# Graph layer with linear attention and routed experts: queries projected beside the values, mix results in two PSUM banks, additions signalled tile by tile, pair one-hots compared in PSUM, gate products on ScalarE

## What was changed

A query pair is now projected in turns 44 to 51, beside the values, after a turn's chunk 3 or 7 (in turn 51 also after its chunk 1), into PSUM bank 6; the values keep to bank 5 alone. The mix results come two to a turn in turns 53 to 59, alternating between banks 5 and 6. The variance and deviation of the mix are made in turn 60. Each mix addition signals by itself, and a router transpose waits for its own tiles. Experts 5 to 7 are loaded after the pairs are placed, since the one-hots of the pairs now lie where those weights go; two waits of VectorE for stores are gone. Those one-hots are compared against numbers in PSUM in place of SBUF, and the products with the gates are made by 50 activations of ScalarE instead of ten operations of GpSimd.

```diff
-    A_Q = A_MASK
+    Q_PER_TURN = (2, 1, 1, 2, 1, 2, 1, 3)
+    Q_TURN = [A_V + w for w, n in enumerate(Q_PER_TURN) for _ in range(n)]
+    A_MIX = A_MASK + 2
+    A_STD = A_MIX + (PAIRS - 1) // 2 + 1
...
     def mixed_in(u):
-        return [i for i in range(PAIRS) if A_Q + last_pair(min(2 * i + 1, T - 1) // GB) // 2 + 3 == u]
+        return [i for i in range(PAIRS) if A_MIX + i // 2 == u]
...
-        lane_hot = [norm_all[0:P, 0:T * L].rearrange("p (t q) -> p t q", q=L),
-                    norm_all[0:P, T * L:2 * T * L].rearrange("p (t q) -> p t q", q=L)]
-        block_hot = [accf[:, k * T * 2 * NBLK:(k + 1) * T * 2 * NBLK].rearrange("p (t f j) -> p t f j", f=2, j=NBLK)
-                     for k in range(2)]
+        hot_at = 5 * EB
+        lane_hot = [arena[0:P, hot_at + k * T * L:hot_at + (k + 1) * T * L].rearrange("p (t q) -> p t q", q=L)
+                    for k in range(2)]
...
-            sp.wait_ge(x1_ready, 1)
+            sp.wait_ge(x1_added, T)
...
-            load_expert(5)
-            loaded(2)
-            loaded(3)
...
-            load_expert(6)
-            load_expert(7)
-            for e in range(4, XP):
+            for e in range(2, 5):
+                loaded(e)
+            sp.wait_ge(pairs_placed, 1)
+            for e in range(5, XP):
+                load_expert(e)
+            for e in range(5, XP):
                 loaded(e)
...
-                    pool.wait_ge(pair_blocks_hot, k * len(pair_tiles) + n + 1)
+                    pool.wait_ge(pair_gated, T * k + at.stop)
...
-                    steps.link(pool.tensor_tensor(hot[:, :, 1, :], hot[:, :, 0, :],
-                                                  gate[:, k, at].unsqueeze(2).broadcast_to(shape), ALU.mult))
...
-            act.wait_ge(var_ready, 2)
-            act.activation(rstd, rstd, ACT.Sqrt).then_inc(std_ready, 1)
...
+            for k in range(2):
+                for n, at in enumerate(pair_tiles):
+                    act.wait_ge(pair_blocks_hot, k * len(pair_tiles) + n + 1)
+                    for t in range(at.start, at.stop):
+                        act.activation(block_hot[k][:, t, 1, :], block_hot[k][:, t, 0, :], ACT.Copy,
+                                       scale=gate[:, k, t:t + 1]).then_inc(pair_gated, 1)
...
             def project_v(i):
-                if i == 1:
-                    pe.wait_ge(k_shifted, T // GB)
-                if i >= 2:
-                    pe.wait_ge(v_ready, i - 1)
-                project(i, 5 + i % 2, slice(D, 2 * D), v_psum)
+                if i == 0:
+                    pe.wait_ge(kmaxb_ready, 1)
+                else:
+                    pe.wait_ge(v_ready, i)
+                project(i, 5, slice(D, 2 * D), v_psum)
 
             def project_q(i):
...
-                project(i, 5, slice(2 * D, 3 * D), q_psum)
+                project(i, 6, slice(2 * D, 3 * D), q_psum)
...
-                if i >= 1:
-                    pe.wait_ge(mix_used, i)
+                if i == 1:
+                    pe.wait_ge(q_copied, PAIRS)
+                if i >= 2:
+                    pe.wait_ge(mix_used, i - 1)
...
-                        mm = pe.matmul(ps[0:P, 6, t % 2 * D:(t % 2 + 1) * D],
+                        mm = pe.matmul(ps[0:P, 5 + i % 2, t % 2 * D:(t % 2 + 1) * D],
...
             def transpose_x1(g):
+                pe.wait_ge(x1_added, min((g + 1) * RP, T))
...
-            pe.wait_ge(x1_ready, 1)
             transpose_x1(0)
...
             def add_mix(t0, t1):
                 for t in range(t0, t1):
-                    steps.mark(v.scalar_tensor_tensor(acc_tile(t), Q[:, t * D:(t + 1) * D], rstd[:, t:t + 1], acc_tile(t),
-                                                      ALU.mult, ALU.add))
-                steps.wait()
+                    v.scalar_tensor_tensor(acc_tile(t), Q[:, t * D:(t + 1) * D], rstd[:, t:t + 1], acc_tile(t),
+                                           ALU.mult, ALU.add).then_inc(x1_added, 1)
...
+                    if n == A_STD * GU + 3:
+                        steps.wait()
+                        variance(2)
+                    if n == A_STD * GU + 6:
+                        reciprocal_std(2)
...
-            steps.wait()
-            deviation(2)
             add_mix(0, T)
-            dve.sem_inc(x1_ready, 1)
+            dve.wait_ge(x1_added, T)
...
-            dve.wait_ge(norm_out, 16 * 2 * (T // GB))
-            dve.wait_ge(x1_out, 32)
...
-                    v.tensor_tensor(block_hot[k][:, at, 0, :], block_no.unsqueeze(1).broadcast_to([P, n, NBLK]),
+                    v.tensor_tensor(block_hot[k][:, at, 0, :],
+                                    numbers_ps[0:P, 0:NBLK].unsqueeze(1).broadcast_to([P, n, NBLK]),
...
-                    v.tensor_tensor(lane_hot[k][:, at, :], lane_row[0:P].unsqueeze(1).broadcast_to([P, n, L]),
+                    v.tensor_tensor(lane_hot[k][:, at, :], numbers_ps[0:P, 0:L].unsqueeze(1).broadcast_to([P, n, L]),
```

More of the change, by code:

```diff
@@ L104, in k_maxed_in, with q_projected_in, q_place @@
         return [r for r in range(T // GB) if A_K + last_pair(r) + 1 == u]
+    def q_projected_in(u):
+        return [i for i in range(PAIRS) if Q_TURN[i] == u]
     def q_shifted_in(u):
-        return [r for r in range(T // GB) if A_Q + last_pair(r) // 2 + 1 == u]
+        return [r for r in range(T // GB) if Q_TURN[last_pair(r)] + 1 == u]
+    def q_place(u, k):
+        places = (1, 3, 7) if len(q_projected_in(u)) == 3 else (3, 7)
+        return next((i for at, i in zip(places, q_projected_in(u)) if at == k), None)
     def mixed_in(u):
-        return [i for i in range(PAIRS) if A_Q + last_pair(min(2 * i + 1, T - 1) // GB) // 2 + 3 == u]
+        return [i for i in range(PAIRS) if A_MIX + i // 2 == u]
     def pair_at(u, k, first):
@@ L116, in gps_layer_program @@
     assert all(len(RANK_AT[g]) == 5 for g in range(2, NG)) and RANK_AT[3][-1] < A_K
-    assert max(len(mixed_in(u)) for u in range(TURNS)) <= 3 and sum(len(mixed_in(u)) for u in range(TURNS)) == PAIRS
+    assert len(Q_TURN) == PAIRS and max(Q_TURN) <= A_MASK and A_STD < TURNS
+    assert all(Q_TURN[last_pair(min(2 * i + 1, T - 1) // GB)] + 2 <= A_MIX + i // 2 for i in range(PAIRS))
     ctx = ExitStack()
@@ L289, in gps_layer_program @@
         rxT = work[:, 7 * TX + 4 * T:7 * TX + 4 * T + 2 * RP * DC * P].rearrange("p (k c n) -> p k c n", k=2, n=P)
-        lane_hot = [norm_all[0:P, 0:T * L].rearrange("p (t q) -> p t q", q=L),
-                    norm_all[0:P, T * L:2 * T * L].rearrange("p (t q) -> p t q", q=L)]
-        block_hot = [accf[:, k * T * 2 * NBLK:(k + 1) * T * 2 * NBLK].rearrange("p (t f j) -> p t f j", f=2, j=NBLK)
-                     for k in range(2)]
+        hot_at = 5 * EB
+        lane_hot = [arena[0:P, hot_at + k * T * L:hot_at + (k + 1) * T * L].rearrange("p (t q) -> p t q", q=L)
+                    for k in range(2)]
+        hot_at = hot_at + 2 * T * L
+        block_hot = [arena[0:P, hot_at + k * T * 2 * NBLK:hot_at + (k + 1) * T * 2 * NBLK]
+                     .rearrange("p (t f j) -> p t f j", f=2, j=NBLK) for k in range(2)]
+        assert hot_at + 2 * T * 2 * NBLK <= XP * EB
         pair_tiles = [slice(t0, min(t0 + PT, T)) for t0 in range(0, T, PT)]
@@ L390, in gps_layer_program @@
         expert_map_ready = sem("expert_map_ready")
-        x1_ready = sem("x1_ready")
+        x1_added = sem("x1_added")
         x1_out = sem("x1_out")
@@ L395, in gps_layer_program @@
         pair_blocks_hot = sem("pair_blocks_hot")
+        pair_gated = sem("pair_gated")
         pair_lanes_hot = sem("pair_lanes_hot")
@@ L729, in copy_v @@
                 copy(V4[:, 2 * i:2 * i + n, :, 0:L],
-                     ps[0:P, 5 + i % 2, 0:n * D].rearrange("p (t c n) -> p t c n", t=n, c=DC)).then_inc(v_ready, 1)
+                     ps[0:P, 5, 0:n * D].rearrange("p (t c n) -> p t c n", t=n, c=DC)).then_inc(v_ready, 1)
             def copy_q(i):
@@ L734, in copy_q @@
                 act.wait_ge(q_psum, i + 1)
-                copy(Q[:, 2 * i * D:(2 * i + n) * D], ps[0:P, 5, 0:n * D]).then_inc(q_copied, 1)
+                copy(Q[:, 2 * i * D:(2 * i + n) * D], ps[0:P, 6, 0:n * D]).then_inc(q_copied, 1)
             def exp_q(r):
@@ L763, in _ @@
                         copy_v(pair_at(u, k, A_V))
[L764 to L767, removed]
+                    for v, at in ((u - 1, 7), (u, 1), (u, 3)):
+                        if n == (v * GU + at + 3) // 2 * 2 and q_place(v, at) is not None:
+                            copy_q(q_place(v, at))
+                    if n - u * GU in (2, 6) and (n - u * GU) // 4 < len(mixed_in(u)):
+                        copy_qT(mixed_in(u)[(n - u * GU) // 4])
+                    if n == A_STD * GU + 4:
+                        act.wait_ge(var_ready, 2)
+                        act.activation(rstd, rstd, ACT.Sqrt).then_inc(std_ready, 1)
                 for g in range(2, NG):
@@ L942, in project_v @@
             def project_v(i):
-                if i == 1:
-                    pe.wait_ge(k_shifted, T // GB)
```

(49 more changed lines are left out.)

## The program it belongs to

```python
xn = _layernorm(x)                                   # x: 3125 nodes x 256
# graph part: 53125 edges (src, dst, weight)
support = xn @ W                                     # 256 x 256
gnn = segment_sum(support[dst] * edge_weight[:, None], src, num_segments=3125)
# linear attention over all nodes, 8 heads of 32
q, k, v = split(xn @ Wqkv, 3)
q = softmax(q, over the 32 of a head) * 32 ** -0.5
k = softmax(k, over the nodes)
context = einsum('nd,ne->de', k, v)                  # per head
mix = _layernorm(einsum('de,nd->ne', context, q) @ Wout) * gamma
x = x + gnn + mix
# experts: top 2 of 8, hidden 682
h = _layernorm(x)
gates, idx = top2(softmax(h @ router_w.T))
x = x + sum_e gates_e * ((silu(h @ w1_e) * (h @ w3_e)) @ w2_e)
```

## The kernel as it stood

| what | value |
|---|---|
| time, median of 3 runs (lowest to highest) | 1335.02 us (1334.04 to 1336.4) |
| the profiled execution's own time; its span | 1334.08 us; 1332.3 us |
| mean granted TensorE clock, share of full | 0.937 |
| busy: PE, DVE, ACT, POOL | 1121.9, 761.6, 568.2, 678.4 us |
| the 512 gathers, line 568, POOL | 488.9 us busy, 955 ns each |
| 150 projection products of line 930 (two records each) | 75.1 us busy |
| DVE idle before line 1619 in the expert stage | 284.0 us, ended by ACT |

### Its profile

The page is one execution under the profiler, slowest core; times in us unless marked ns, Lnnn a source line. Parts: engine busy times, 40 slices in busy tenths (PEclk is TensorE's granted clock), DMA queues, the critical chain, the costliest instruction groups (busy, mean ns, idle before and its releaser), DMA issues.

```text
span 1332.3 us, 18888 instructions
## 1 busy us (share of the span) xinstructions
PE 1121.9 (84%) x4902; PEld 870.9 (65%) x4903; DVE 761.6 (57%) x1416; ACT 568.2 (43%) x1634; POOL 678.4 (51%) x774
## 2 busy tenths in 40 slices
PE   0888688868878999698777756599999999999996
PEld 0786566647646887587655446467777777777774
DVE  7796879887886888845597785712222222222221
ACT  1846687668865888633243212011111211211121
POOL 0006777677777777777774610623333333333332
PEclk9997899988998999899899975799999999999998
DMA  6202334533355333354735358011122121112221
GB/s 159 78 24 83 104 107 94 102 107 107 96 96 115 107 106 104 103 110 130 279 105 197 87 117 297 9 24 32 31 32 35 33 34 31 31 31 31 33 34 20
DMA packets 46797, 115.12 MB, mean 86 GB/s; under 512 B 11588, under 2 KB 20152, under 8 KB 46603
## 3 DMA queue, kind: packets, MB, share of 16 engines
q0 software_dynamic: 35328, 81.83, 27.1%
q1 hardware_dynamic: 10690, 30.73, 6.9%
q10 hardware_dynamic: 710, 1.75, 0.6%
HBM read 97.20 MB, written 17.07 MB: 86 GB/s over the span
## 4 chain that ended last, share of the span: by engine, by line
PE 62%; DVE 20%; issue 8%; ACT 4%; DMA 2%; POOL 2%; DVEq 1%; POOLq 0%; ACTq 0%
PE ps L1111 20%; PE ps L1126 11%; PE ps L924 10%; PE ps L889 7%; DVE state L1520 5%; PE ps L930 3%; PE ps L1119 3%; DVE arena L1329 2%; PE ps L1073 1%; PE ps L873 1%; DVE arena L1193 1%; PE ps L987 1%; DMA state<-support_table,work 1%; ACT state L689 1%; DVE arena L1327 1%
## 5 line engine op out<-in xcount | busy, mean ns | idle before, releaser
L568 POOL DMA_INDIRECT state<-support_table,work x512 | 488.9, 955 | 278.3 <-issue 106.9
L924 PE MATMUL ps<-state 128*125 128x256 f32 x1024 | 308.2, 408 | 83.4 <-DVE state L1520 40.2
L924 PEld LDWEIGHTS ps<-state 128*125 128x125 f32 x1024 | 188.5, 197 | 161.4 <-issue 80.7
L1520 DVE TENSOR_TENSOR state<-state,ps 125x256 f32 x512 | 213.8, 418 | 125.7 <-PE ps L924 80.8
L1111 PE MATMUL ps<-arena,work 128*128 x896 | 269.4, 453 | 0.8 <-ACT work L630 0.7
L889 PE MATMUL ps<-arena 125*128 125x272 f32 (+3 forms) x850 | 232.1, 397 | 7.5 <-ACT arena L673 4.0
L1111 PEld LDWEIGHTS ps<-arena,work 128*128 128x128 f32 x896 | 166.7, 191 | 79.2 <-issue 3.7
L1619 DVE TENSOR_TENSOR work<-ps,work 128x682 f32<-128x682 f32 x56 | 48.6, 869 | 284.0 <-ACT work L808 284.0
L689 ACT ACTIVATE state<-state,work 128x125 f32<-128x125 f32 x512 | 163.6, 386 | 111.1 <-DVE state L1376 111.0
L670 ACT ACTIVATE arena<-arena 125x136 f32<-125x136 f32 (+3 forms) x425 | 159.5, 391 | 104.4 <-DVE arena L1329 104.1
L889 PEld LDWEIGHTS ps<-arena 125*128 125x128 f32 x850 | 165.4, 198 | 36.3 <-issue 10.2
(11 more groups left out here) (210 smaller groups left out, 986.0 us busy)
## 6 DMA issues: line engine op xcount, KB each, us to landing
arena<-in_w_up SPq DMA_DIRECT2D x32, 341.0 KB, 7.1
state<-support_table,work POOLq DMA_INDIRECT x512, 2.8
arena<-in_w_down SPq DMA_DIRECT2D x16, 384.0 KB, 9.1
support_table<-state SPq DMA_DIRECT2D x5, 560.0 KB
x_out<-state SPq DMA_DIRECT2D x1, 2800.0 KB
norm_table<-state SPq DMA_DIRECT2D x5, 560.0 KB
state<-in_x SPq DMA_DIRECT2D x3, 560.0 KB
state<-in_x ACTq DMA_DIRECT2D x2, 560.0 KB
```

The lines of the kernel that those rows point to most:

```text
L568: pool.indirect_dma_start(out=gbuf[:, n % RG, :], out_offset=None, in_=support_table, in_offset=bass.IndirectOffsetOnAxis(ap=gidx[:, n:n + ...
L924: pe.matmul(slot_ps(n), onehot[:, n % RG, :], gbuf[:, n % RG, :], start=True, stop=True)\
L1520: v.tensor_tensor(a, a, slot_ps(n), ALU.add).then_inc(chunk_added, 1)
```

## A guess before measuring

GpSimd's gathers were taken to bound the chunk stage until 700 us, then mix results stalling the ring; GpSimd bounded the pair stage. Terms -6 - 3 - 5 + 2 = -12 gave 1323 us, range 1312 to 1332.

## Measured

New time over old: 0.9973, so close to no change.

| | before | after |
|---|---|---|
| median of 11 runs (lowest to highest) | 1333.07 us (1330.04 to 1336.4) | 1331.08 us (1326.25 to 1332.31) |
| the profiled execution's own time; its span | 1334.08 us; 1332.3 us | 1326.25 us; 1324.5 us |
| mean granted TensorE clock | 0.937 | 0.932 |

The ratio of the times is 0.9973, 95% interval 0.9963 to 0.9983: about 3.6 us faster (0.27% of 1333; 2.3 to 4.9 us by the interval), where 12 us were forecast. The two medians lie 2.0 us apart. This document reckons with the ratio, which has the interval. The profiled execution of after is the fastest of its 11, and its 7.8 us are not the typical gain.

What follows compares the result with a forecast made beforehand.

Steps and rivals of the forecast that it cites:

- that lag: Chunk stage, turns 44 to 51: 13 query pairs at 1.9 us add 25 us to an already busy TensorE.
- Net for the chunks: Chunk stage: thinning the 700 to 740 us stretch and giving the mix two banks gains 6 us net.
- The other term: Chunk stage from 700 us: mix results held to one bank stall the ring, losing gathers about 11 us.
- The router stage: Behind the last chunk: additions start at once, transposes about 10 us earlier, 3 us gained.
- the mechanism named: Router stage: earlier transposes mostly not gained; after four copies ScalarE waits for the variance, nine of thirteen copies follow.
- The pair stage: Pair stage, bound by GpSimd: 50 scalings on ScalarE take 13.5 us, stage falls from 22 to 17 us, 5 gained.
- The first row gather: Start of the experts: loading experts 5 to 7 beside the first row gathers loses 1 to 2 us.

Runs made afterwards that it cites:

- the chunk part alone: Kernel before with only the queries moved to turns 44 to 51 and mix results two to a turn in two banks; ratio 1.0003 to before.
- the part behind the chunks alone: Changed kernel with queries, mix results and their banks put back as before, everything behind the last chunk kept; 1330.28 against 1333.78 us, ratio 0.9976.

## Review

### Why the prediction was wrong

The forecast was 12 us faster, to 1323 us. The kernel became 3.6 us faster (ratio 0.9973, 0.9963 to 0.9983).

**The main cause: the chunk stage gained nothing, because the ring of 16 gather buffers was spent twice.** GpSimd starts a gather every 1.25 us as long as a buffer is free, and what the starts fall behind that pace is the loss. Before, the gathers lost 17.3 us from 560 us on, nearly all behind 700 us, where the mix results stalled them. In the changed kernel they lost 16.5 us: 2.4 behind 700 us, but 13.5 between 640 and 700 us, where nothing had been lost.

Two loads meet there. The first is TensorE's: 13 query projections, 25 us, went into turns in which TensorE was busy 19.4 of 20 us. The ring did take up that lag at first. GpSimd keeps its 15.1 us of gathers per 20 us until 620 us, and 14.7 in the next 20. But 13 of the 16 buffers are then in use at 620 us, where before it was 3. The second is VectorE's: at this point the last query groups' softmax, the masked context and the mix weights fall to it within three turns. Two groups' shifts and divisions alone are 12.8 us. From 640 to 680 us GpSimd is busy 21.4 us where before it was 30.2, 9 gathers of 0.95 us fewer. Between 700 and 740 us it is busy 28.5 us instead of 19.6, the same 9 gathers won back.

What is left at the chunks' end is within the spread of the runs. With the chunk part alone in the kernel, the ratio to before was 1.0003 (0.9994 to 1.0011). The four profiled executions with the new chunk stage and no work left out ended it between 775.3 and 778.9 us, the two with the old one at 778.1 and 778.3 us.

That both loads carry the loss was shown by taking them away one by one. With the query projections at half their cost for TensorE the kernel took 1321.39 us beside 1335.35 before, a ratio of 0.9898. The gathers then lost 8.3 us instead of 16.5, with 8 buffers in use at 620 us. With VectorE's shift and division of the last two of five query groups left out it took 1320.86 us, a ratio of 0.9895. The gathers then lost 7.5 us, though 13 buffers were in use at 620 us as in the changed kernel. Each is 10 us better than the changed kernel by the ratios. Of these, 8 to 9 us are the gathers' time, and where the rest lies is not shown. Each load carries about half of the loss, and neither is the whole cause.

Two rivals did not hold. One is the five experts' weights, now loaded in one burst there at a DMA share of 0.95. With two of them loaded some 60 us later the share was 0.68, GpSimd's busy time there stayed at 21.6 us, and the ratio at 0.9974. With VectorE's part left out the share was 0.99, and GpSimd was busy 29.1 us. The other is TensorE's clock: its mean granted share of full speed from 640 to 680 us is 0.83 where before it was 0.99. With half the query projections it was lower still, 0.74, and GpSimd was busy 27.5 us. No run parts what won the time back behind 700 us, the second bank or the mix results coming two to a turn.

So the failed step is "I expect the ring to absorb about 15 us of that lag, and the gathers to lose some 5 us. Net for the chunks: 6 us gained". The gathers lost about 14 us there, and the net was about 0. The prediction took the lag as the only user of the ring, and did not lay VectorE's work of the query groups over the turns it would move to. The other term was mis-sized too: the loss behind 700 us was put at 11 us, with the gathers ending at 767 us, but the last one starts at 769.7 us, and the loss was 17.2 us, of which 14.8 were won back.

**The router stage: 3 us forecast, 2.7 measured, by the mechanism named.** Its transposes start 10.8 us earlier behind the last chunk (1.0 us instead of 11.8), and most of that is given back: ScalarE, after four of thirteen copies, waits 11.23 us for the variance, and TensorE stands 7.81 us behind it. The square root comes 1.8 us sooner, and the rest of the stage is 0.9 us shorter.

**The pair stage: 5 us forecast, 5.8 measured in the changed kernel (22.1 to 16.3 us) and 5.2 with the part behind the chunks alone (16.9 us).** ScalarE's 50 products were put at 13.5 us and took 11.7. The end was set by something else, TensorE's 50 placing products, 13.6 us from the first to the last at a mean granted clock of 0.77 over the stage. Their line hid behind GpSimd's 20 us before. So the stage fell to near the forecast 17 us by luck in part: GpSimd's limit went, as said, but the next one was TensorE's placing of the pairs, which the prediction did not name.

**The first row gather: 1 to 2 us forecast, 3.6 measured.** Its rows were used 6.6 us after the issue instead of 2.95, with three experts' weights issued from 2.5 us ahead of it. In four other profiled executions with the loads placed so, it was 7.0 to 7.8 us. With those loads held back until two row tiles were transposed it was 2.9 us again, and the ratio to before was 0.9946 (0.9928 to 0.9964). The Trainium skill, in "DMA: Bandwidth & Descriptors", section "Queues, rings and completion order", says that a DMA engine goes round-robin between the queues it has work for, a whole packet at a time. By that rule a small gather is slowed but not held until the bulk loads end, and the trace agrees: when its rows were in use, at 855.52 us, the last expert's weights were still being issued (from 854.68 us).

The ledger: forecast -6 - 3 - 5 + 2 = -12. Measured by stages, 0 - 2.7 - 5.5 + 4 = -4 (the pair stage between its two values, 5.8 and 5.2, and the first row gather between 3.6 and the 4.3 with the part behind the chunks alone), beside -3.6 for the change and -3.2 us (ratio 0.9976, 0.9965 to 0.9988) for its part behind the chunks alone. The range of 1312 to 1332 held the median of 1331.08, but at its slow edge.

Left open: how far a better spread of the query groups would keep the 10 us that each of the two reduced kernels showed, since both left work out. No such placement was tried.

### What to carry to other kernels

A buffer ring is a budget that is spent once. When work is moved into a stretch where one engine is full, lay the work that follows on every engine over the next turns as well, because the lag arrives there with little slack left (here 3 of 16 buffers). A signal per tile gains only up to the next wait that covers all tiles, here the variance. And a bulk load started just ahead of a small gather on the critical path cost 3.6 us or more here. Started behind that gather, with the load needed late, it cost little: the experts took 469.6 us, beside 469.0 in the changed kernel.

### What the runs showed of the hardware

VectorE's comparisons against numbers in PSUM ran at the same speed beside a busy GpSimd as alone. Before, with both inputs in SBUF, the first 280-column one, with GpSimd idle, took 0.45 us, and the first 640-column one, begun before GpSimd's first operation at 835.63 us, took 0.82 us. Beside GpSimd they took 0.90 and 1.27 us:

```profile
835.09 0.45 DVE L1598 TENSOR_TENSOR state<-small,work 125x280 f32<-125x280 f32 x1
835.46 0.82 DVE L1601 TENSOR_TENSOR state<-lane_row,work 125x640 f32<-125x640 f32 x1
...
836.20 0.90 DVE L1598 TENSOR_TENSOR state<-small,work 125x280 f32<-125x280 f32 x1
...
837.02 1.27 DVE L1601 TENSOR_TENSOR state<-lane_row,work 125x640 f32<-125x640 f32 x1
```

With one of the inputs in PSUM they average, over ten each, 0.440 and 0.813 us, and the one at 834.51 us lies wholly inside an operation of GpSimd:

```profile
834.30 0.66 POOL L617 TENSOR_TENSOR arena<-arena,small 125x280 f32<-125x280 f32 x1 [0.50 <-ACT arena L820]
834.51 0.44 DVE L1614 TENSOR_TENSOR arena<-ps,work 125x280 f32<-125x280 f32 x1
...
L1618 DVE TENSOR_TENSOR arena<-ps,work 125x640 f32<-125x640 f32 x10 | 8.1, 813 | 0.0
L1614 DVE TENSOR_TENSOR arena<-ps,work 125x280 f32<-125x280 f32 x10 | 4.4, 440 | 0.0
```

The Trainium skill, "GPSIMD Engine Reference", section "Specifications", states that GpSimd shares its SBUF interfaces with VectorE and contends with VectorE instructions that have two SBUF inputs. These rows agree. GpSimd's remaining product went from 0.74 to 0.66 us, and in the kernel before the last one, with VectorE done, took 0.65 us.
